# Row counts folded a tile later, weights loaded in quarters, and the edges' steps placed anew in a graph attention kernel

## The edit

`fold_parts(n)` goes from chunk 6 of tile 2n to chunk 1 of tile 2n + 1 (the last to tile 14, chunk 3). The weights are loaded one quarter (256 KB) per tile in tiles 0 to 7 instead of four quarters in tiles 0 and 1, each weight has a semaphore of its own, and its halves are turned after tiles 5, 6, 9 and 10 instead of 3 to 6. The edges' steps begin about a tile earlier on both engines; on VectorE the last four tiles are written out, with the scores ahead of tile 14 and the rows' weights behind it; on TensorE the sums of rows, `over_heads` and `edge_rows` go into tiles 14 and 15. The same arithmetic is done.

```diff
@@ -262,7 +262,7 @@
         cps = pb("cps", [P, H])
         fy = cps[:, P:2 * P]
 
-        names = """calm_done pairs_in last_pairs_in w_in bias_in f_bias_in const_pool const_dve consts_done plain_done last_zeroed
+        names = """calm_done pairs_in last_pairs_in w_in0 w_in1 bias_in f_bias_in const_pool const_dve consts_done plain_done last_zeroed
             xh_done diff_done xl_done0 xl_done1 w_turned keys_done adjv1_in adjv2_in
             cast_a cast_d mask_free maskT_done mm_done y_done fold_ready folded fold_used
             count_done var_done std_done shift_done norm_done count_out
@@ -346,12 +346,11 @@
             for t in range(3, 5):
                 load_half(sp, t, 0)
 
-            def load_weights(w):
-
-                for a in range(A):
-                    sp.dma_start(wraw[R * a:R * (a + 1), w, :].rearrange("p (j n) -> p j n", n=P),
-                                 (Wq, Wk)[w][:, P * a:P * (a + 1)].rearrange("(j r) n -> r j n", r=R))\
-                        .then_inc(S["w_in"], 16)
+            def load_weights(w, a):
+
+                sp.dma_start(wraw[R * a:R * (a + 1), w, :].rearrange("p (j n) -> p j n", n=P),
+                             (Wq, Wk)[w][:, P * a:P * (a + 1)].rearrange("(j r) n -> r j n", r=R))\
+                    .then_inc(S[f"w_in{w}"], 16)
 
             def load_biases():
                 for w, src in enumerate((bq, bk)):
@@ -362,11 +361,11 @@
             for t in range(T):
                 if t + 5 < T:
                     load_half(sp, t + 5, 0)
-                if t < 2:
-                    load_weights(t)
-                if t == T - 4:
+                if t < 2 * A:
+                    load_weights(t // A, t % A)
+                if t == 2 * A:
                     load_biases()
-                if t == T - 2:
+                if t == T - 3:
                     sp.wait_ge(S["count_done"], len(BATCH))
                     sp.dma_start(count_dram.rearrange("(p t) o -> p (t o)", p=P), count[:, :])\
                         .then_inc(S["count_out"], 16)
@@ -547,7 +546,7 @@
                     cast(t + 3, range(A))
                     if t + 6 < T:
                         load_half(act_e, t + 6, 1)
-                if t == T - 1:
+                if t == T - 2:
                     a.activation(warm[:, 1:2], self_col[:, :], ACT.Exp)
                     edge_exps()
                     a.activation(warm[:, 2:3], self_col[:, :], ACT.Sqrt)
@@ -760,28 +759,32 @@
                 first_low(t, C - 1)
 
             PE_HOOKS = {
-                (12, 6): [lambda: edge_slots(0, C1, "f_act1_done", "f_slot1_done")],
-                (13, 3): [first_edges],
-                (13, 6): [lambda: edge_slots(C1, EC + 1, "f_act2_done", "f_slot2_done")],
-                (14, 0): [second_edges],
-                (14, 2): [spread_edges],
-                (15, 3): [lambda: edge_heads(0), lambda: edge_heads(1)],
-                (15, 5): [lambda: edge_sums(0, 6)],
-                (15, 7): [lambda: edge_sums(6, 12)],
+                (11, 7): [lambda: edge_slots(0, C1, "f_act1_done", "f_slot1_done")],
+                (12, 2): [first_edges],
+                (13, 2): [lambda: edge_slots(C1, EC + 1, "f_act2_done", "f_slot2_done")],
+                (13, 4): [second_edges],
+                (13, 6): [spread_edges],
+                (14, 3): [lambda: fold_parts(len(BATCH) - 1)],
+                (14, 5): [lambda: edge_heads(0)],
+                (14, 6): [lambda: edge_heads(1)],
+                (14, 7): [lambda: edge_sums(0, 4)],
+                (15, 0): [lambda: edge_sums(4, 8)],
+                (15, 1): [lambda: edge_sums(8, 12)],
+                (15, 2): [lambda: edge_sums(12, 14)],
+                (15, 4): [over_heads],
+                (15, 6): [edge_rows],
+                (15, 7): [lambda: edge_sums(14, 15)],
             }
             for t in range(2, T):
                 ready(t)
                 for c in range(C):
                     for hook in PE_HOOKS.get((t, c), ()):
                         hook()
-                    if t % OG == 0 and c == 6:
+                    if t % OG == 1 and c == 1 and t < T - 1:
                         fold_parts(t // OG)
                     high(t, c)
                     ins = low(t, c)
                 ins.then_inc(S["mm_done"], 1)
-            edge_sums(12, 15)
-            over_heads()
-            edge_rows()
             edge_sums(15, T)
             row_means()
 
@@ -911,11 +914,13 @@
 
             tiles = Chain(dve, S["dve_tile"])
 
-            def plain_rows(t):
+            def plain_sums(t):
                 dve.wait_ge(S["mm_done"], t + 1)
                 dve.wait_ge(S["count_done"], 1 + next(n for n, (lo, hi) in enumerate(BATCH) if lo <= t < hi))
                 v.scalar_tensor_tensor(out=yy[:, t, :], in0=xs[:, t, :], scalar=kx[:, t:t + 1], in1=ps[t % PB][:, :],
                                        op0=ALU.mult, op1=ALU.add).then_inc(S["y_done"], 1)
+
+            def plain_stats(t):
                 dve.wait_ge(S["y_done"], t + 1)
                 tiles(v.bn_stats(stats[:, t, :], yy[:, t, :]))
                 tiles(v.bn_aggr(mv[:, t, :], stats[:, t, :]))
@@ -1014,6 +1019,10 @@
                                             op0=ALU.add, op1=ALU.mult))
                 v.tensor_tensor(hot[:, lo:hi, :], times(iota_f[:, 1:SL + 1], hi - lo), wide(slot[:, lo:hi], SL),
                                 ALU.is_equal).then_inc(S[done], 1)
+
+            def slots_found():
+                dve.wait_ge(S["f_compact_done"], 1)
+                v.tensor_copy(ffound[:, :], cps[0:SL, 0:3]).then_inc(S["f_found_done"], 1)
 
             def edges_found():
                 v.tensor_copy(total[:, :], eb[:, EC:EC + 1])
@@ -1063,7 +1072,7 @@
             def turn_weights(n):
 
                 w, half = n // 2, slice(2 * (n % 2), 2 * (n % 2) + 2)
-                dve.wait_ge(S["w_in"], 16 * A * (w + 1))
+                dve.wait_ge(S[f"w_in{w}"], 16 * A)
                 v.transpose(wT[:, w, half, :].rearrange("p i (j r) -> p i j r", r=R),
                             wraw[:, w, :].rearrange("p (j b i) -> p i j b", b=R, i=HT)[:, half])\
                     .then_inc(S["w_turned"], 1)
@@ -1112,11 +1121,14 @@
                 fast(v.scalar_tensor_tensor(out=fd, in0=ftot[:, 2:3], scalar=1.0, in1=fm[:, :], op0=ALU.add,
                                             op1=ALU.subtract))
 
-            def finish_rows():
-                row = fq[:, 2, :]
+            row = fq[:, 2, :]
+
+            def join_edges():
                 fast(v.tensor_scalar(fq[:, 0, :], fg[:, 0, :], fd, None, ALU.mult))
                 dve.wait_ge(S["f_edges_done"], 1)
                 fast(v.tensor_tensor(fq[:, 1, :], ea[:, 0:P], fq[:, 0, :], ALU.add))
+
+            def finish_rows():
                 dve.wait_ge(S["f_y_done"], 1)
                 fast(v.scalar_tensor_tensor(out=row, in0=fy, scalar=ftot[:, 1:2], in1=fq[:, 1, :],
                                             op0=ALU.mult, op1=ALU.add))
@@ -1161,36 +1173,50 @@
             setup(v.reciprocal(inv_e0[:, :], plain_e0[:, :]))
             setup(v.tensor_scalar(two_e0[:, :], inv_e0[:, :], 2.0, None, ALU.mult))
 
-            for t in range(T):
-                if t == T - 2:
-                    dve.wait_ge(S["f_compact_done"], 1)
-                    v.tensor_copy(ffound[:, :], cps[0:SL, 0:3]).then_inc(S["f_found_done"], 1)
+            for t in range(T - 4):
                 if t % OG == 0:
                     row_scales(t // OG)
-                if t == T - 1:
-                    scores()
-                plain_rows(t)
-                if t == T - 2:
-                    edges_found()
-                if t == T - 1:
-                    row_weights()
-                if t + TB < T:
-                    transpose_mask(t + TB)
+                plain_sums(t)
+                plain_stats(t)
+                transpose_mask(t + TB)
                 plain_scale(t)
-                if 3 <= t < 3 + HT:
-                    turn_weights(t - 3)
-                if t == T - 5:
+                if t in (5, 6, 9, 10):
+                    turn_weights((5, 6, 9, 10).index(t))
+                if t == T - 6:
                     find_active(0, C1, "adjv1_in", C1, "f_act1_done")
                     make_hots(0, C1, "f_slot1_done", "f_hot1_done")
-                if t == T - 4:
-                    find_active(C1, EC, "adjv2_in", EC2, "f_act2_done")
-                    make_hots(C1, EC, "f_slot2_done", "f_hot2_done")
-                if t == T - 2:
-                    compare_edges()
-                    count_chunks()
-                    row_counts()
-                    for w in range(2):
-                        turn_rows(w)
+
+
+            find_active(C1, EC, "adjv2_in", EC2, "f_act2_done")
+            row_scales((T - 4) // OG)
+            plain_sums(T - 4)
+            make_hots(C1, EC, "f_slot2_done", "f_hot2_done")
+            plain_stats(T - 4)
+            slots_found()
```

(24 more changed lines are left out.)

## The program it belongs to

```python
q = (inst_feature[sub] @ Wq.T + bq).reshape(-1, HEADS, DK)
k = (inst_feature[obj] @ Wk.T + bk).reshape(-1, HEADS, DK)
att = ((q * k).sum(-1) / np.sqrt(DK)).T
scores = jnp.zeros((HEADS, n, n)).at[:, sub, obj].set(att)
scores = jnp.where((1.0 - aggregator_matrix).astype(bool)[None], -jnp.inf, scores)
scores = scores.at[:, di, di].set(1e-07)
attn = jax.nn.softmax(scores, axis=2)
x = _layernorm(x + (attn.sum(axis=0) / HEADS) @ inst_feature, axis=-1)
```

## The kernel as it stood

| | before |
|---|---|
| time, median of 3 runs | 176.76 us (175.0 to 177.09) |
| time of the profiled execution | 173.9 us |
| span of the profiled execution | 172.1 us |
| busy: TensorE, VectorE, ScalarE, GpSimd | 140.3, 109.3, 72.4, 82.5 us |
| mean granted TensorE clock | 0.925 of full speed |
| bytes moved by DMA | 27.92 MB, mean 162 GB/s |

### Its profile

One profiled execution on the slowest core, in us unless ns is written; L12 is line 12 of the kernel. 1 busy time (PEld: TensorE's weight loads), 2 busy tenths in 40 slices (PEclk: granted clock), 3 DMA queues, 4 the chain that ended last, 5 costly groups with the idle time before them and its releaser, 6 DMA issues.

```text
span 172.1 us, 2596 instructions
## 1 busy us (share of the span) xinstructions
PE 140.3 (82%) x850; PEld 65.2 (38%) x850; DVE 109.3 (64%) x337; ACT 72.4 (42%) x174; POOL 82.5 (48%) x89
## 2 busy tenths in 40 slices
PE   7988999685999999399999999999989609983200
PEld 2433334232444444144444444446434207552100
DVE  4397799656685950499998776579652982337500
ACT  0475586356678200677267765570220310501100
POOL 1777778777777777777777775000000330000020
PEclk9999999997899999999999999999999975996555
DMA  5999999999999999888977998031002020000100
GB/s 156 251 299 328 386 315 199 192 236 229 194 231 223 189 329 261 204 205 240 235 179 232 245 216 246 1 118 38 0 4 122 15 80 4 0 4 0 67 15 0
DMA packets 19177, 27.92 MB, mean 162 GB/s; under 512 B 4268, under 2 KB 8748, under 8 KB 19160
## 3 DMA queue, kind: packets, MB, share of 16 engines
q1 hardware_dynamic: 11304, 17.00, 39.2%
q10 hardware_dynamic: 5200, 10.49, 24.3%
q0 software_dynamic: 2656, 0.23, 1.7%
HBM read 23.45 MB, written 4.27 MB: 161 GB/s over the span
## 4 chain that ended last, share of the span: by engine, by line
PE 42%; DMA 20%; DVE 15%; ACT 10%; issue 4%; SPq 3%; POOLq 1%; ACTq 1%; DVEq 0%
PE ps L596 18%; PE ps L602 17%; DMA adjf<-in_adj_dram 12%; DMA xs<-in_x_dram 8%; ACT mask L493 5%; DVE area L1141 3%; DVE maskT L888 2%; PE cps L669 2%; ACT xh L480 2%; SPq L299 1%; DVE yy L917 1%; ACT xl L485 1%; DVE stats L920 1%; PE ea L650 1%; PE cps L631 1%
## 5 line engine op out<-in xcount | busy, mean ns | idle before, releaser
L400 POOL DMA_INDIRECT adjv<-in_adj_dram,key_i x79 | 77.8, 985 | 27.1 <-issue 23.8
L596 PE MATMUL ps<-xh,maskT 128*128 128x512 f16 x256 | 76.4, 385 | 2.5 <-DVE maskT L888 1.9
L602 PE MATMUL ps<-xl,maskT 128*128 128x512 f16 x256 | 76.0, 383 | 1.0 <-ACT xl L485 0.5
L493 ACT ACTIVATE mask<-adjf 128x512 f16<-128x512 f32 x58 | 36.7, 644 | 16.5 <-DMA adjf<-in_adj_dram 16.4
L602 PEld LDWEIGHTS ps<-xl,maskT 128*128 128x128 bf16 x256 | 25.0, 99 | 32.9 <-ACT xl L485 1.8
L596 PEld LDWEIGHTS ps<-xh,maskT 128*128 128x128 f16 x256 | 23.9, 99 | 32.2 <-DVE maskT L888 4.0
L888 DVE STREAM_TRANSPOSE maskT<-mask 128x1024 f32<-128x1024 f32 x16 | 19.9, 1242 | 17.3 <-ACT mask L493 17.0
L506 ACT ACTIVATE yb<-yy,shift,rstd 128x512 f32<-128x512 f32 x16 | 13.0, 814 | 17.1 <-DVE shift L927 17.1
L917 DVE SCALAR_TENSOR_TENSOR yy<-xs,kx,ps 128x512 f32<-128x512 f32 x16 | 11.9, 742 | 10.9 <-PE ps L602 10.2
L400 POOL DMA_INDIRECT fg<-in_x_dram,fi x2 | 2.3, 1130 | 30.0 <-DVE fsub_i L1023 29.7
L500 ACT ACTIVATE std<-mv 128x1 f32<-128x1 f32 x16 | 3.2, 202 | 31.4 <-DVE mv L922 25.8
(11 more groups left out here) (160 smaller groups left out, 89.4 us busy)
## 6 DMA issues: line engine op xcount, KB each, us to landing
adjf<-in_adj_dram ACTq DMA_DIRECT2D x32, 256.0 KB
adjf<-in_adj_dram SPq DMA_DIRECT2D x32, 256.0 KB
out_dram<-yb SPq DMA_DIRECT2D x7, 512.0 KB, 4.3
xs<-in_x_dram ACTq DMA_DIRECT2D x3, 512.0 KB, 15.4
xs<-in_x_dram SPq DMA_DIRECT2D x3, 512.0 KB, 16.2
adjv<-in_adj_dram,key_i POOLq DMA_INDIRECT x79
yy<-in_L_gnn_Wq_dram SPq DMA_DIRECT2D x4, 256.0 KB
yy<-in_L_gnn_Wk_dram SPq DMA_DIRECT2D x4, 256.0 KB
```

The costliest lines, as they stand in the source:

```text
L400: pool.indirect_dma_start(out=out_, out_offset=None, in_=table, in_offset=bass.IndirectOffsetOnAxis(ap=index, axis=0)).then_inc(S[done], 16)
L493: ins = a.activation(by_word(t, q), columns(t, q), ACT.Copy, accum_out=parts[:, t, q:q + 1])
L596: ins = mm(ps[t % PB][:, :], maskT[:, t % TB, c, :, b], xh[:, 2 * c + b, :], start=(c == 0 and b == 0), stop=False)
L602: ins = mm(ps[t % PB][:, :], maskB[:, t % TB, c, :, b], xl[:, 2 * c + b, :], start=False, stop=(c == C - 1 and b == 1))
```

## A guess before measuring

TensorE, running sixteen mask tiles one after another, was taken to set the end through its waits. Middle 4.3 plus tail 2.7 minus edges 0.5 gave 6.5 us off 176.76, so 170.3 us, range 165.5 to 175.

## Measured

New time over old: 0.950, so faster.

The changed kernel took 165.73 us, median of 4 runs (164.78 to 169.37), against 175.88 us before; the ratio is 0.950, 95% interval 0.938 to 0.961. The profiled executions took 166.67 and 173.9 us, with spans of 164.9 and 172.1 us, so the two traces differ by 7.2 us where the medians differ by 10.2.

What follows compares the result with a forecast made beforehand.

Steps and rivals of the forecast that it cites:

- Middle: Tiles up to 7: folding later and moving weights out of tile 7's way removes TensorE's row-count waits; gain 4.3 us.
- the first wait's return: Middle: folding a tile later lets a tile's last two chunks run before the row-count wait, returning about 1.7 us.
- Edges: Last three tiles: edge rows gathered a tile earlier, but a new wait, moved matmuls and splits; about 0.5 us lost.
- The wait of 3.8 us for the turned edge rows in tile 14: TensorE reaches the heads while VectorE still does comparison, tile 13's rows and row scales ahead of the turn; 3.8 us.
- small matmuls moved in among the last tiles' chunks and for more splits: Edges: some 2.3 us of small matmuls move from behind the last tile, and more splits cost about 1 us.
- Tail: After the last variance: edge-row weights move into tile 15; last rows, their store and the scatter come about 2.7 us sooner.
- The slower case: Transposes behind later row scales leave TensorE maskless 1-2 us per tile pair; about 181 us with edge wait; chance 0.06.

## Looking back

### Why the prediction was right, and where its terms were off

The forecast was 170.3 us, with a range of 165.5 to 175; measured were 165.73 us against 175.88, ratio 0.950. The direction held, and so did the mechanisms that were named; one wait was overlooked, and the time lies only 0.2 us inside the range's lower end. The terms were sized as follows, in the two traces, whose spans are 172.1 and 164.9 us. That they sum to 7.2 us there, near the forecast's 6.5, is luck: the middle gave 2.3 us and the tail 1.0 us more than was counted, and the edges lost 2.6 us more.

**The main cause.** Most of the gain comes from the middle of the kernel, from the later fold and the spread weights together: with these two parts alone, and the edges' steps left as they were, the kernel took 167.69 us against 175.96. Two waits of TensorE go, 2.60 us in tile 2 and 2.67 us in tile 6. Neither part does it alone: with the fold alone (173.53 us) TensorE came to tile 7 early and stood 5.18 us for its mask; with the weights alone (171.1 us) the wait in tile 2 stayed, 3.12 us. The mask of tile 7 was late since eight weight loads held SyncE's queue for 13.1 us ahead of that tile's load; spread over eight tiles each takes 0.43 to 1.15 us, and the mask is turned at 60.6 instead of 71.2 us (at 61.8 with the weights spread and nothing else changed). How much of these 10.6 us is the late issue (5.9 us) and how much the bytes in the way was not tried apart.

**Middle, forecast 4.3 us, found 6.6.** The step that failed is the size of the first wait's return: it was put at the 1.7 us of two chunks, and the whole 2.6 us went. And a term was missing: behind tile 2's wait the clock was granted at half for a while, which cost 1.55 us (two tiles took 15.4 us there, and 13.85 us in a second execution of the same kernel whose clock did not fall). That makes 2.6 + 2.7 + 1.55, less 0.3 us by which the first tiles came later. The 1.55 us comes back only because the wait in tile 6 goes as well: in that second execution TensorE came sooner to tile 6 and stood there 3.29 us instead of 2.67, until tile 7's mask was there.

**Edges, forecast a loss of 0.5 us, found a loss of about 3.1.** The wait of 3.8 us for the turned edge rows in tile 14 was right: 3.72 us, with VectorE doing the comparison, tile 13's rows and the row scales ahead of the turn, as the forecast had it. But the forecast looked no further back than the last three tiles. In tile 11 VectorE turned a half of the second weight, 1.99 us, just ahead of the search for active pairs, on which the edges' slots now wait a tile earlier: 2.49 us of standing and 1.4 us of halved clock. With that turn moved behind the search and the step after it (`make_hots`) the wait was 0.37 us, the clock stayed up and the kernel took 163.49 us, ratio 0.922 to the kernel before. With the edges' part alone, the weights being turned early, there was no wait there at all. The last three tiles themselves came out about 0.8 us shorter instead of 0.5 us longer (6.6 - 3.9 + 0.8 = 3.5 us, by which tile 15's last matmul ends sooner). The forecast had counted 3.3 us for small matmuls moved in among the last tiles' chunks and for more splits; the sums of rows, `over_heads` and the edges' rows take 4.8 us there against 3.1 before, 1.7 us more.

**Tail, forecast 2.7 us, found 3.7.** The rows' weights left the tail as forecast, and the last reciprocal starts 2.3 us behind the last matmul instead of 4.9, close to the forecast's 2.7. The size was off since the forecast let the last reciprocal, and so the last store, set the end; in both traces the scatter followed the edges' own rows, whose span behind the last matmul fell from 9.6 to 5.85 us.

**The slower case** that was named, transposes behind the later row scales leaving TensorE without a mask, did not come: TensorE's waits for masks are 1.9 us in both traces, all ahead of tile 3.

**What stays open.** The terms sum to 7.2 us in the traces, and the medians differ by 10.2: the traced execution of the kernel before, 173.9 us, lies 2.0 us under its median, and that of the changed kernel, 166.67 us, 0.9 above. What the longer executions of the kernel before hold is not shown. A later load of tile 7 is one candidate: in the four traces of kernels whose weight loads stood in a row, its mask was turned between 69.99 and 72.19 us. A fall of the clock behind tile 6's wait is another, as with the edges' steps alone, where that wait was 4.65 us and the clock averaged 0.66 from 73 to 78 us.

### What to carry to other kernels

When a wait goes on the bottleneck engine, ask at once which wait stands next behind it, and what releases that one: with the later fold alone, TensorE came early to tile 7 and stood 5.18 us for a mask that was no sooner there. For the same reason time lost ahead of such a wait, to the clock for example, may not reach the end at all. Loads that are needed late should not stand in a row ahead of a load that is needed soon, on the same engine's queue; spread over the tiles, their issues took 0.43 to 1.15 us each instead of 1.4 to 1.8. And when work is moved earlier in an engine's program, read what that engine does just ahead of the new place, for another part of the same change may have moved work there too.

### What the runs showed of the hardware

An issue on SyncE's queue is not of fixed length: a 256 KB weight load held it 0.43 to 1.15 us in the changed kernel, where the loads are spread, and 5.72 / 4 = 1.4 to 7.36 / 4 = 1.8 us on average in the kernel before, where four stood in a row; a store behind them held it 3.51 us instead of 0.37.

TensorE's clock fell to half behind waits of 2.5, 2.6, 3.1, 4.7 and 5.2 us between the tiles' matmuls, and around the longer waits for the edge rows (3.7 and 5.8 us), but not behind waits of 2.0, 2.7 and 3.3 us in two executions of the kernel before. So a wait of 2.5 to 3.3 us may or may not cost more than itself: 1.4 to 1.7 us more where the clock fell behind 2.5 to 4.7 us (two tiles took 15.4 to 15.5 us instead of 13.85, and in tile 11 the way from the edges' slots to `first_edges` 4.41 us instead of 2.97), and about 2.5 us behind the one of 5.2 us (an estimate from a mean clock of 0.50 from 73.5 to 78.5 us).
